# Selective-scan layer on 8 cores: the end state of a chunk copied by POOL ahead of its product instead of by VectorE

## The chip, the cores and the metric

The kernel runs on the 8 cores of one Trainium2 chip. Each core executes the same program on its own share of the batch, and the cores exchange nothing. The time is device microseconds (us) of the slowest core. The kernel before takes 1100.07 us, the median of three runs (1099.84 to 1102.12).

Engines are named as in the profile: PE is TensorE, DVE is VectorE, ACT is ScalarE, POOL is GpSimd and SP is the queue that issues the DMAs.

## The reference

The input `u` is 32 x 1024 x 512 in fp32. A layer norm without weights is followed by a selective scan and a linear layer with fp8 rounding, and both are added to the input:

```python
xn = layernorm(x)                                   # x: (32, 1024, 512)
x_dbl = xn @ W_x.T                                  # 64 + 16 + 16 columns
delta_r, Bm, Cm = split(x_dbl, [64, 80])
delta = softplus(delta_r @ W_dt.T + b_dt)           # (b, l, 512)
A_bar = exp(delta[..., None] * -exp(log_A))         # (b, l, 512, 16)
b_el  = delta[..., None] * Bm[:, :, None, :] * xn[..., None]
h[l]  = A_bar[l] * h[l-1] + b_el[l]                 # scan over l, h[-1] = 0
y     = einsum('bldn,bln->bld', h, Cm) + xn * D_param
out   = x + y + fake_fp8(xn) @ fake_fp8(weight).T + bias
```

`fake_fp8` rounds to e4m3 with one scale for the whole tensor, so every core first reads all of `u` to find the largest value.

## The kernel before, in words

The program has two parts. Until about 318 us a prologue reads all of `u`, forms the statistics and the scales, and prepares the first chunk. Then come eight chunks, numbered 0 to 7, of 512 positions (L = 512) of one sequence each. Two chunks make one sequence: an even chunk (q == 0) starts its scans from 0, the odd one after it (q == 1) from the state at the last position of the even one.

A chunk is worked through in 16 steps, one for each state index n, and a step has four units c, one for each block of 128 of the 512 inner channels. A slot is n * 4 + c. For each unit ACT makes `avals` (A_bar, line 593) and one quarter of `bT` (delta * x * B, line 517), PE transposes `bT` into a PSUM bank `BP` (line 1065, two banks), and DVE scans both into `h` (line 872). When two units of a step are scanned, POOL multiplies that half of `h` in place by C (line 440, "product" below; P0 is the one for units 0 and 1, P1 that for units 2 and 3). Three steps later PE adds all of the step's products into the PSUM banks `Y` (`add_up`, line 1026). `h` has five buffers, one for a step.

Between the units the next chunk is prepared, by tables of slots. Of these the text names: on DVE `power` (line 823), `step` at slot 14 (line 830, one TENSOR_SCALAR over 128 x 2048 bf16, in place in SBUF) and `take_Y` at slots 9 to 12 (line 835, which waits for the chunk before to be added up whole); on POOL `add_delta` after steps 7 and 9 (line 410), `round_up` after steps 11 and 12 (line 416) and `round_back` after steps 13 and 14 (line 422), and in chunk 0 four more roundings after steps 0 to 3; on PE the projections at slots 8, 10, 12 and 14 (line 956) and `pre0` at slot 17 (line 944).

Each engine works its own queue in the order of the code, and semaphores tie them together. `scan_done` counts scans, `prod_done` products, `sum_done` added units, `state_saved` saved half states.

The scans of an even chunk leave the last position of `h` for the odd chunk. It has to be saved before POOL multiplies `h` by C. In the kernel before DVE does that: `save_state` (line 842) is a TENSOR_REDUCE over one element, from two units of `h` to `state[:, n]`, 128 x 2 numbers. It waits for the scans by `scan_done`. The half of units 0 and 1 is saved behind scan c = 2, that of units 2 and 3 behind scan c = 0 of the next step, so POOL, which in an even chunk waits for `state_saved`, starts a product one scan later than `scan_done` would let it.

Of the kernel before, what the change touches and what calls it, by code (L numbers as in the profile page):

```python
# [8 lines left out]
ALU = mybir.AluOpType  # L9
ACT = mybir.ActivationFunctionType  # L10
AX_X = mybir.AxisListType.X

P = 128
NC = 4
CORES = 8
L = NC * P
D = 512
NS = 16
# [3 lines left out]
NH = 5  # L22
# [101 lines left out]
def build(nc, u, W_x, W_dt, b_dt, log_A, D_param, weight, bias, out):  # L124
# [15 lines left out]
    with ExitStack() as ctx:  # L140
        def sb(name, shape, dt=F32):
            return ctx.enter_context(nc.sbuf_tensor(name, shape, dt))
# [4 lines left out]
        def sem(name):  # L147
            return ctx.enter_context(nc.semaphore(name))
# [21 lines left out]
        h = sb("h", [P, NH, NC, L])  # L170
        crep = sb("crep", [P, NCREP, L])
        state = sb("state", [P, NS, NC])
# [117 lines left out]
        scan_done = sem("scan_done")  # L290
# [3 lines left out]
        state_saved = sem("state_saved")  # L294
# [11 lines left out]
        def wait(eng, s, value):  # L306

            if value > 0:
                eng.wait_ge(s, value)
# [78 lines left out]
        @block.gpsimd  # L388
        def _(pool):
            g = nc.gpsimd  # L390


            g.memset(ident[:, :], 0.0)
            g.memset(stats, 0.0)
            g.memset(minus_share, -1.0 / D)
            g.memset(WdtT[:, :], 0.0)
            g.memset(dbl[:, :], 1.0)
            g.memset(ones, 1.0).then_inc(zeroed, 1)
            pool.wait_ge(zeroed, 1)
            g.affine_select(out=ident[:, :], in_=ident[:, :], compare_op=ALU.not_equal, fill=1.0, base=0,  # L400
                            pattern=[[-1, P]], channel_multiplier=1).then_inc(consts_ready, 1)

            halves_of = [slice(0, NC // 2), slice(NC // 2, NC)]

            def add_delta(Q, q, half):

                cs = halves_of[half]
                pool.wait_ge(sums_ready, NC * Q + 2 * half + 2)
                pool.wait_ge(lost_ready, NC * Q + 2 * half + 2)
                g.tensor_tensor(delta[:, q, cs], soft[:, cs], lost[:, cs], ALU.subtract).then_inc(delta_ready, 1)  # L410

            def round_up(Q, q, half):

                cs = halves_of[half]
                pool.wait_ge(step_ready, Q + 1)
                g.tensor_tensor(shift[:, cs], xnT[:, q, cs], xq[:, q, cs], ALU.add).then_inc(shifted, 1)

            def round_back(Q, q, half):

                cs = halves_of[half]  # L420
                pool.wait_ge(shifted, 2 * Q + half + 1)
                g.tensor_tensor(xq[:, q, cs], shift[:, cs], xq[:, q, cs], ALU.subtract).then_inc(xq_ready, 1)

            stages = {stage.__name__: stage for stage in (add_delta, round_up, round_back)}


            for half in range(2):
                add_delta(0, 0, half)

            def body(kind, K, q):  # L430
                for n in range(NS):
                    step = K * NS + n
                    pool.wait_ge(crep_loaded[step % NCREP], 16 * (step // NCREP + 1))
                    for half, cs in enumerate(halves_of):
                        hn = h[:, step % NH, cs]
                        if q == 0:
                            pool.wait_ge(state_saved, 2 * (K // 2 * NS + n) + half + 1)
                        else:
                            pool.wait_ge(scan_done, NC * step + 2 * half + 2)
                        g.tensor_tensor(hn, hn, crep[:, step % NCREP].unsqueeze(1).to_broadcast([P, NC // 2, L]),  # L440
                                        ALU.mult).then_inc(prod_done, 1)
                    if kind == "first" and n in POOL_FIRST:
                        stage, half = POOL_FIRST[n]
                        stages[stage](0, 0, half)
                    if kind != "last" and n in POOL_AT:
                        stage, half = POOL_AT[n]
                        stages[stage](K + 1, 1 - q, half)

            for_chunks(pool, body)

        @block.scalar
# [159 lines left out]
        def _(dve):  # L611
            v = nc.vector
# [222 lines left out]
                v.scalar_tensor_tensor(xt[:, Q % NX, i], Y[i][:, :], scales[:, 5:6], xt[:, Q % NX, i],  # L835
                                       ALU.mult, ALU.add).then_inc(y_taken, 1)

            def save_state(K, n, half):

                cs = slice(half * NC // 2, half * NC // 2 + NC // 2)  # L840
                dve.wait_ge(scan_done, NC * (K * NS + n) + 2 * half + 2)
                v.tensor_reduce(state[:, n, cs], h[:, (K * NS + n) % NH, cs, L - 1:L], AX_X,  # L842
                                ALU.max).then_inc(state_saved, 1)

            for c in range(NC):
                ins = v.tensor_scalar(diagD[:, c], ident[:, :], Dcol[:, c:c + 1], scales[:, 3:4], ALU.mult, ALU.mult)
            ins.then_inc(diagD_ready, 1)
# [11 lines left out]
            def body(kind, K, q):  # L859
                for n in range(NS):  # L860
                    for c in range(NC):
                        unit = K * (NS * NC) + n * NC + c
                        slot = n * NC + c
                        if kind != "first" and slot in TAKE_AT:
                            take_Y(K - 1, TAKE_AT.index(slot))
                        if c == 0:

                            wait(dve, sum_done, (K * NS + n - NH + 1) * NC)
                        dve.wait_ge(a_ready, unit + 1)
                        dve.wait_ge(b_ready, unit + 1)  # L870
                        initial = 0.0 if q == 0 else state[:, n, c:c + 1]
                        v.tensor_tensor_scan(h[:, (K * NS + n) % NH, c], avals[:, n % 2, c], BP[unit % NBP][:, :],  # L872
                                             initial, ALU.mult, ALU.add).then_inc(scan_done, 1)
                        if q == 0 and c == 2:
                            save_state(K, n, 0)
                        if q == 0 and c == 0 and n:
                            save_state(K, n - 1, 1)
                        if q == 1 and c == 0 and n == 0:
                            save_state(K - 1, NS - 1, 1)
                        if kind != "last":  # L880
                            for name in now(DVE_AT, slot):
                                what, i = parts(name)
                                if what == "sum":
                                    add_log(kind, K, K + 1, 1 - q, i)
                                elif what == "lost":
                                    lose_one(kind, K, K + 1, i)
                                elif what == "turn":
                                    times_x(kind, K, K + 1, 1 - q, i)
                                elif what == "power":
                                    power(kind, K, K + 1, 1 - q, i)  # L890
                                else:
                                    step(K + 1, 1 - q)
# [224 lines left out]
```

## Time and profile before

| what | us |
|---|---|
| median of 3 runs | 1100.07 |
| the profiled execution | 1104.2 |
| its span, from first to last instruction (core 2, the slowest) | 1102.4 |
| spans of the 8 cores | 1092.5 to 1102.4 |
| DVE busy | 997.1 (90%) |
| ACT busy | 925.7 (84%) |
| PE busy | 883.6 (80%) |
| POOL busy | 709.7 (64%) |
| POOL products, line 440, 256 of them | 603.3 |
| state reduces, line 842, 128 of them | 16.5 |

Durations on DVE, ACT and POOL overlap their neighbours a little: the next instruction of an engine may start shortly before the one ahead of it ends in the record, so the time an instruction adds to a row of others is the distance of the starts, not its duration. A row "x4" of a timeline is four instructions of one kind that follow each other.

### The profile page before, as it was taken

Reading aid. Unit: us, or ns where it says so; the run is one execution under the profiler, and the core shown is the slowest. Engines: PE = TensorE matmul, PEld = TensorE weight load, DVE = VectorE, ACT = ScalarE, POOL = GpSimd, SP = SyncE. Lnnn points to the kernel's source line nnn. Section 1 sums busy time; section 2 is a strip of 40 time slices with the busy share of each in tenths; the row PEclk is TensorE's granted clock in tenths of the full one; section 3 lists DMA queues with packets and bytes.
Section 4 is the critical chain, followed back from the end, with each engine's and each line's share of the span. In section 5 each row is a group of like instructions: output and inputs, shape, how many; then the busy total and the mean of one; then the engine's idle time right before and its main releaser. Section 6 shows DMA issues by size and latency. Waiting matters only on the chain.

```text
span 1102.4 us, 17484 instructions; the slowest of 8 cores (1092.5 to 1102.4 us)
## 1 busy us (share of the span) xinstructions
PE 883.6 (80%) x6107; PEld 741.5 (67%) x6107; DVE 997.1 (90%) x1299; ACT 925.7 (84%) x1751; POOL 709.7 (64%) x315
## 2 busy tenths in 40 slices
PE   3697679893558887888889878888987888897997
PEld 3696678893246676677667666766766676776875
DVE  4999999999779899889989988998998899889987
ACT  1768857775479999899999979999997999999884
POOL 1000000000049899699979978997997799799996
PEclk9859866665769999999999999999999999999999
DMA  8999989993101211231331132113113211311311
GB/s 241 258 277 300 311 253 278 264 278 110 30 10 39 78 45 51 70 88 40 82 83 48 44 82 78 39 51 123 39 42 84 79 48 44 83 39 40 96 59 58
DMA packets 63245, 120.25 MB, mean 109 GB/s; under 512 B 5075, under 2 KB 5075, under 8 KB 63158
## 3 DMA queue, kind: packets, MB, share of 16 engines
q1 hardware_dynamic: 63158, 119.13, 37.4%
q8 instruction: 49, 0.80, 0.3%
q14 instruction: 38, 0.31, 0.1%
HBM read 110.47 MB, written 8.65 MB: 108 GB/s over the span
## 4 chain that ended last, share of the span: by engine, by line
PE 35%; ACT 26%; DVE 20%; issue 9%; DMA 6%; POOL 3%; SPq 0%; DVEq 0%; POOLq 0%; ACTq 0%
PE BP L1065 11%; ACT bT L517 10%; ACT avals L593 9%; PE Y L1026 7%; DVE h L872 6%; PE Y L984 5%; DVE xt L659 3%; DMA h<-in_L_attn_u 3%; PE Y L1043 2%; PE M L944 2%; POOL h L440 2%; DMA work<-in_L_attn_u 2%; DVE xnT L659 2%; PE BP L994 2%; DVE soft L800 2%
## 5 line engine op out<-in xcount | busy, mean ns | idle before, releaser
L440 POOL TENSOR_TENSOR h<-h,crep 128x1024 f32<-128x1024 f32 x256 | 603.3, 2391 | 83.8 <-DVE state L842 47.8
L1065 PE MATMUL BP<-ident,bT 128*128 128x128 f32 x2048 | 327.7, 283 | 99.9 <-DVE h L872 49.5
L517 ACT ACTIVATE bT<-duT,BT 128x512 f32<-128x512 f32 x512 | 363.8, 711 | 36.0 <-PE BP L1065 28.9
L1065 PEld LDWEIGHTS BP<-ident,bT 128*128 128x128 f32 x2048 | 229.8, 142 | 199.1 <-DVE h L872 107.4
L593 ACT ACTIVATE avals<-delta,Aneg 128x512 f32<-128x512 f32 x512 | 363.0, 710 | 0.0
L872 DVE TENSOR_TENSOR_SCAN h<-avals,state,BP 128x512 f32<-128x512 f32 x256 | 314.3, 1266 | 30.0 <-PE BP L1065 15.0
L872 DVE TENSOR_TENSOR_SCAN h<-avals,BP 128x512 f32<-128x512 f32 x256 | 304.7, 1211 | 35.7 <-ACT avals L593 23.6
L1026 PE MATMUL Y<-ident,h 128*128 128x128 f32 x2048 | 307.9, 274 | 2.8 <-POOL h L440 2.8
L1026 PEld LDWEIGHTS Y<-ident,h 128*128 128x128 f32 x2048 | 241.3, 141 | 3.5 <-POOL h L440 3.5
L410 POOL TENSOR_TENSOR delta<-soft,work 128x1024 f32<-128x1024 f32 x16 | 38.8, 2427 | 299.7 <-DVE work L808 299.7
L994 PEld LDWEIGHTS BP<-duT,h 128*128 128x128 f32 x384 | 69.0, 263 | 10.1 <-ACT h L533 10.1
L994 PE MATMUL BP<-duT,h 128*128 128x2 f32 x384 | 66.2, 289 | 5.7 <-ACT h L533 4.7
L984 PE MATMUL Y<-ident,avals 128*128 128x128 f32 x312 | 54.9, 344 | 16.8 <-DMA avals<-in_L_attn_u 16.7
L984 PE MATMUL Y<-ident,work 128*128 128x128 f32 x312 | 57.6, 357 | 12.2 <-DMA work<-in_L_attn_u 12.2
L659 DVE TENSOR_TENSOR_SCAN xt<-delta 128x256 f32<-128x256 f32 x96 | 60.6, 672 | 2.1 <-ACT delta L549 1.2
L540 ACT ACTIVATE bT<-BP 128x3 f32<-128x3 f32 x64 | 10.7, 167 | 61.1 <-PE BP L994 60.9
L984 PEld LDWEIGHTS Y<-ident,avals 128*128 128x128 f32 x312 | 48.8, 185 | 17.8 <-DMA avals<-in_L_attn_u 17.8
L984 PEld LDWEIGHTS Y<-ident,work 128*128 128x128 f32 x312 | 52.1, 194 | 12.9 <-DMA work<-in_L_attn_u 12.9
L932 PE MATMUL M<-ident,xn 128*128 128x128 f32 x128 | 22.2, 308 | 24.9 <-ACT xn L469 17.8
L533 ACT ACTIVATE h<-Y 128x384 f32<-128x384 f32 x64 | 30.1, 470 | 11.7 <-PE Y L984 11.7
L984 PE MATMUL Y<-ident,h 128*128 128x128 f32 x144 | 28.3, 372 | 9.7 <-DMA h<-in_L_attn_u 9.6
L932 PEld LDWEIGHTS M<-ident,xn 128*128 128x128 f32 x128 | 16.4, 158 | 28.7 <-issue 26.8
(161 smaller groups left out, 1052.6 us busy)
## 6 DMA issues: line engine op xcount, KB each, us to landing
crep<-c_rows SPq DMA_DIRECT2D x128, 256.0 KB, 3.2
work<-in_L_attn_u SPq DMA_DIRECT2D x26, 1024.0 KB, 8.1
avals<-in_L_attn_u SPq DMA_DIRECT2D x26, 1024.0 KB, 8.3
h<-in_L_attn_u SPq DMA_DIRECT2D x12, 1024.0 KB, 8.3
xt<-in_L_attn_u SPq DMA_DIRECT2D x8, 1024.0 KB, 7.9
out<-xt SPq DMA_DIRECT2D x8, 1024.0 KB, 7.0
h<-in_L_ffn_weight SPq DMA_DIRECT2D x1, 1024.0 KB
c_rows<-dbl SPq DMA_DIRECT2D x8, 32.0 KB, 7.1
```

Source lines behind the costliest of these rows:

```text
L410: g.tensor_tensor(delta[:, q, cs], soft[:, cs], lost[:, cs], ALU.subtract).then_inc(delta_ready, 1)
L440: g.tensor_tensor(hn, hn, crep[:, step % NCREP].unsqueeze(1).to_broadcast([P, NC // 2, L]), ALU.mult).then_inc(prod_done, 1)
L517: ins = a.activation(bT[:, s % 2, i], duT[:, q, i], ACT.Copy, scale=BT[:, q, i, n:n + 1])
L533: a.activation(folds[:, b % 2, columns], Y[b % NC][:, columns], ACT.Copy).then_inc(folds_copied, 1)
L593: a.activation(avals[:, n % 2, c], delta[:, q, c], ACT.Exp, scale=Aneg[:, c, n:n + 1]).then_inc(a_ready, 1)
L659: return v.tensor_tensor_scan(out, x[:, 0:D // 2], x[:, D // 2:D], start, op, op)
L872: v.tensor_tensor_scan(h[:, (K * NS + n) % NH, c], avals[:, n % 2, c], BP[unit % NBP][:, :], initial, ALU.mult, ALU.add).then_inc(scan_don ...
L932: last = t.transpose(bank[:, j * P:(j + 1) * P], xn[:, j, i * P:(i + 1) * P], ident[:, :])
L984: last = t.matmul(Y[b % NC][:, k * P:(k + 1) * P], landing[b % LANDINGS][:, tile, c * P:(c + 1) * P], ident[:, :], is_transpose=True, star ...
L994: last = t.matmul(BP[b % 2][:, 2 * k:2 * k + 2], folds[:, b % 2, k * P:(k + 1) * P], minus_share, start=True, stop=True)
L1026: last = t.matmul(Y[i][:, c * P:(c + 1) * P], blocks[:, c, i * P:(i + 1) * P], ident[:, :], is_transpose=True, start=(first and c == 0), s ...
L1065: last = t.transpose(BP[unit % NBP][:, j * P:(j + 1) * P], bT[:, buffer, j, c * P:(c + 1) * P], ident[:, :])
```

## The change

In an even chunk POOL now copies the last position of a half of `h` to `state` itself, directly in front of the product of that half. It waits for `scan_done` first, in even and odd chunks alike, then copies, then waits for its own copy (`state_saved`), then multiplies. DVE's `save_state` and its three calls are gone. In odd chunks DVE waits for `state_saved` before the scans of units 0 and 2, since another engine now writes what they read.

```diff
                     for half, cs in enumerate(halves_of):
                         hn = h[:, step % NH, cs]
+                        pool.wait_ge(scan_done, NC * step + 2 * half + 2)
                         if q == 0:
+                            g.tensor_copy(state[:, n, cs].unsqueeze(2), hn[:, :, L - 1:L]).then_inc(state_saved, 1)
                             pool.wait_ge(state_saved, 2 * (K // 2 * NS + n) + half + 1)
-                        else:
-                            pool.wait_ge(scan_done, NC * step + 2 * half + 2)
                         g.tensor_tensor(hn, hn, crep[:, step % NCREP].unsqueeze(1).to_broadcast([P, NC // 2, L]),
                                         ALU.mult).then_inc(prod_done, 1)
...
-            def save_state(K, n, half):
-
-                cs = slice(half * NC // 2, half * NC // 2 + NC // 2)
-                dve.wait_ge(scan_done, NC * (K * NS + n) + 2 * half + 2)
-                v.tensor_reduce(state[:, n, cs], h[:, (K * NS + n) % NH, cs, L - 1:L], AX_X,
-                                ALU.max).then_inc(state_saved, 1)
-
...
                         dve.wait_ge(a_ready, unit + 1)
                         dve.wait_ge(b_ready, unit + 1)
+                        if q == 1 and c % 2 == 0:
+                            dve.wait_ge(state_saved, 2 * (K // 2 * NS + n) + c // 2 + 1)
                         initial = 0.0 if q == 0 else state[:, n, c:c + 1]
                         v.tensor_tensor_scan(h[:, (K * NS + n) % NH, c], avals[:, n % 2, c], BP[unit % NBP][:, :],
                                              initial, ALU.mult, ALU.add).then_inc(scan_done, 1)
-                        if q == 0 and c == 2:
-                            save_state(K, n, 0)
-                        if q == 0 and c == 0 and n:
-                            save_state(K, n - 1, 1)
-                        if q == 1 and c == 0 and n == 0:
-                            save_state(K - 1, NS - 1, 1)
```

On POOL, in step 1 of chunk 0 (L440 is the product, L416 `round_up`), the kernel before has:

```order
L440 TENSOR_TENSOR h<-h,crep 128x1024 [waits state_saved,crep_loaded1]
L440 TENSOR_TENSOR h<-h,crep 128x1024 [waits state_saved]
L416 TENSOR_TENSOR work<-xnT,xq 128x1024 [waits step_ready]
L440 TENSOR_TENSOR h<-h,crep 128x1024 [waits state_saved,crep_loaded2]
```

and the changed one, whose rows here begin with the copy of its second half:

```order
L438 COPY state<-h 128x2 [waits scan_done]
L440 TENSOR_TENSOR h<-h,crep 128x1024 [waits state_saved]
L416 TENSOR_TENSOR work<-xnT,xq 128x1024 [waits step_ready]
L438 COPY state<-h 128x2 [waits scan_done,crep_loaded2]
L440 TENSOR_TENSOR h<-h,crep 128x1024 [waits state_saved]
L438 COPY state<-h 128x2 [waits scan_done]
L440 TENSOR_TENSOR h<-h,crep 128x1024 [waits state_saved]
```

Every product of an even chunk has a copy of its own ahead of it and waits for that copy, where it waited for DVE.

On DVE, around slot 14 of an even chunk (L872 the scan, L835 `take_Y`, L842 the state, L830 `step`), the kernel before has:

```order
L872 SCALAR_TENSOR_TENSOR h<-avals,BP 128x512
L842 TENSOR_REDUCE state<-h 128x2
L835 SCALAR_TENSOR_TENSOR xt<-Y,scales,xt 128x512
L872 SCALAR_TENSOR_TENSOR h<-avals,BP 128x512
L835 SCALAR_TENSOR_TENSOR xt<-Y,scales,xt 128x512
L872 SCALAR_TENSOR_TENSOR h<-avals,BP 128x512
L842 TENSOR_REDUCE state<-h 128x2
L872 SCALAR_TENSOR_TENSOR h<-avals,BP 128x512 x2
L842 TENSOR_REDUCE state<-h 128x2
L830 TENSOR_SCALAR xq<-xq 128x2048
```

and the changed one, with the scan now on line 867:

```order
L835 SCALAR_TENSOR_TENSOR xt<-Y,scales,xt 128x512
L867 SCALAR_TENSOR_TENSOR h<-avals,BP 128x512
L835 SCALAR_TENSOR_TENSOR xt<-Y,scales,xt 128x512
L867 SCALAR_TENSOR_TENSOR h<-avals,BP 128x512 x3
L830 TENSOR_SCALAR xq<-xq 128x2048
L867 SCALAR_TENSOR_TENSOR h<-avals,BP 128x512 x7
```

The reduces are gone from between the scans, and `step` stands directly behind the scan of slot 14.

## Rows read from the trace of the kernel before

**Rows 1.** The page: the span, and part 1, busy time of each engine.

```profile
span 1102.4 us, 17484 instructions; the slowest of 8 cores (1092.5 to 1102.4 us)
PE 883.6 (80%) x6107; PEld 741.5 (67%) x6107; DVE 997.1 (90%) x1299; ACT 925.7 (84%) x1751; POOL 709.7 (64%) x315
```

**Rows 2.** Groups by line: count, busy us, mean ns, idle before, releasers.

```profile
L440 POOL TENSOR_TENSOR h<-h,crep 128x1024 f32<-128x1024 f32 x256 | 603.3, 2391 | 83.8 <-DVE state L842 47.8 <-DVE h L872 35.6
...
L842 DVE TENSOR_REDUCE state<-h 128x2 f32<-128x2 f32 x128 | 16.5, 129 | 0.0
```

**Rows 3.** Busy time by stretch: chunk 2 (even), chunk 3 (odd).

```profile
516.00:612.00 96.00, 82.82 (x616) 67.09 (x615) 88.35 (x116) 92.51 (x155) 86.26 (x38) 1.00 0.25 67
612.00:714.00 102.00, 84.99 (x621) 68.73 (x620) 93.47 (x88) 93.17 (x156) 90.39 (x40) 0.98 0.22 63
```

**Rows 4.** Timeline of DVE, chunk 2, slots 12 to 16: start, us, instruction.

```profile
536.84 0.13 DVE L842 TENSOR_REDUCE state<-h 128x2 f32<-128x2 f32 x1
536.89 2.32 DVE L872 TENSOR_TENSOR_SCAN h<-avals,BP 128x512 f32<-128x512 f32 x2
539.12 0.13 DVE L842 TENSOR_REDUCE state<-h 128x2 f32<-128x2 f32 x1
539.17 0.79 DVE L830 TENSOR_SCALAR xq<-xq 128x2048 bf16<-128x2048 bf16 x1
539.88 2.32 DVE L872 TENSOR_TENSOR_SCAN h<-avals,BP 128x512 f32<-128x512 f32 x2
```

**Rows 5.** Timeline of POOL, chunk 2, steps 1 to 4.

```profile
526.75 9.36 POOL L440 TENSOR_TENSOR h<-h,crep 128x1024 f32<-128x1024 f32 x4
537.04 7.64 POOL L440 TENSOR_TENSOR h<-h,crep 128x1024 f32<-128x1024 f32 x3 [0.94 <-DVE state L842]
```

**Rows 6.** Chain that ended last, chunk 2, behind slot 15: start, us, what.

```profile
541.14 0.66 PE BP L1065 x4
```

**Rows 7.** Timeline of DVE, chunk 3, slot 14.

```profile
635.77 3.82 DVE L830 TENSOR_SCALAR xq<-xq 128x2048 bf16<-128x2048 bf16 x1
```

**Rows 8.** Timeline of POOL, chunk 3, steps 1 to 3.

```profile
629.66 9.38 POOL L440 TENSOR_TENSOR h<-h,crep 128x1024 f32<-128x1024 f32 x4
640.86 2.36 POOL L440 TENSOR_TENSOR h<-h,crep 128x1024 f32<-128x1024 f32 x1 [1.82 <-DVE h L872]
```

**Rows 9.** Timeline of PE, chunk 3, slot 16.

```profile
640.84 1.12 PE L1065 MATMUL BP<-ident,bT 128*128 128x128 f32 x4 [3.57 <-DVE h L872]
```

**Rows 10.** Timeline of POOL at the program's start.

```profile
2.20 0.10 POOL L395 MEMSET duT<- 128x2 f32 x1
...
3.15 0.21 POOL L398 MEMSET duT<- 128x128 f32 x1
3.60 0.29 POOL L400 TENSOR_SCALAR_AFFINE_SELECT ident<-ident 128x128 f32<-128x128 f32 x1 [0.24 <-POOL duT L398]
```

**Rows 11.** Timeline of DVE, chunk 2, scan c = 3 of step 9.

```profile
578.32 1.21 DVE L872 TENSOR_TENSOR_SCAN h<-avals,BP 128x512 f32<-128x512 f32 x1
```

**Rows 12.** Timeline of POOL, chunk 2: P1 of step 9; step 15 and the next P0.

```profile
581.69 2.37 POOL L440 TENSOR_TENSOR h<-h,crep 128x1024 f32<-128x1024 f32 x1 [0.78 <-DVE state L842]
...
618.01 7.09 POOL L440 TENSOR_TENSOR h<-h,crep 128x1024 f32<-128x1024 f32 x3
```

**Rows 13.** Timeline of PE, chunk 3, slot 8: adding step 15 of chunk 2, then the projection.

```profile
623.27 0.60 PE L1026 MATMUL Y<-ident,h 128*128 128x128 f32 x4
624.51 1.07 PE L956 MATMUL M<-xnT,WxT 128*96 128x512 f32 x2 [0.65 <-ACT xnT L481]
```

**Rows 14.** Chain that ended last, chunks 6 and 7: P1 of step 15.

```profile
1016.17 2.42 POOL h L440
...
1018.63 0.67 PE Y L1026 x4
```

**Rows 15.** Timeline of DVE, chunk 7, slot 9.

```profile
1019.33 0.75 DVE L835 SCALAR_TENSOR_TENSOR xt<-Y,scales,xt 128x512 f32<-128x512 f32 x1 [1.10 <-PE Y L1026]
```

**Rows 16.** Timeline of DVE, chunk 0, slot 14.

```profile
340.19 1.97 DVE L830 TENSOR_SCALAR xq<-xq 128x2048 bf16<-128x2048 bf16 x1
```

## The prediction

> **What bounds the kernel now.** I read the page first [rows 1]: DVE is busy for 90% of the span, ACT for 84%, POOL for 64%. That looks like a kernel in which every instruction taken from DVE pays. It is an average over a prologue in which POOL has nothing to do, so the second view is the busy time by chunk [rows 3]. In even chunk 2 ACT is busy for 92.5 of 96 us and DVE for 88.4; in odd chunk 3 both for about 93 of 102 us. POOL is busy for 86 of 96 and 90 of 102 us. So three engines run close together, the removed reduces sit in the even chunks, where ACT is the fuller one, and POOL, to which the copies go, has about 10 us to spare in a chunk, part of it in places where it waits for a state (47.8 us in all) [rows 2].
>
> The third view is the timelines around two places where one engine holds the others.
>
> First, `step` (line 830) at slot 14. It takes 0.79 us in chunk 2 [rows 4], but 3.82 us in chunk 3 [rows 7] and 1.97 us in chunk 0 [rows 16]. In chunks 2 and 3 a POOL instruction is under way when it starts, and it ends 0.55 us after one ends: in chunk 2 P1 of step 2 ends at 537.04 + 2.37 = 539.41 [rows 5], `step` at 539.96; in chunk 3 POOL's last of four ends at 629.66 + 9.38 = 639.04 [rows 8], `step` at 639.59. This is a lock between the two engines, and what DVE pays depends on where POOL stands. It is on the path: PE waits 3.57 us behind it in chunk 3 [rows 9], and in chunk 2 the chain goes through the scan of slot 15 behind it to PE [rows 6].
>
> Second, the end of chunk 6. POOL's last product ends at 1016.17 + 2.42 = 1018.59, PE adds it at 1018.63 [rows 14], and DVE's `take_Y` waits 1.10 us for PE [rows 15]. From there to the end DVE is passed on late by whatever POOL is late.
>
> **What the change removes.** 4 even chunks x 16 steps x 2 halves = 128 reduces, 129 ns each, 16.5 us of DVE in the records [rows 2]. They overlap their neighbours: the reduce at 539.12 moves the next start to 539.17, so one costs about 0.05 us, and all of them 128 x 0.05 = 6.4 us where DVE is the bound. Mostly it isn't: behind slot 15 of an even chunk ACT and PE set the pace. On the path are some four reduces a chunk ahead of slot 14, 0.2 us, and there the lock decides (below).
>
> It also removes POOL's wait for them. P1 of step 9 in chunk 2 starts at 581.69 [rows 12], though its scan ended at 578.32 + 1.21 = 579.53 [rows 11]. With about 0.08 us for the semaphore it could start at 579.61: 2.08 us of POOL time come back there. Earlier waits of POOL matter less, since it reaches step 9 with nothing queued either way.
>
> **What it adds.** 128 copies on POOL, each with a wait for its own end ahead of the product. The trace has no such copy. Cost c of one, from below: the smallest POOL instruction, a memset of 128 x 2, takes 0.10, and PE picked up a POOL semaphore 0.04 us after [rows 10, 14], so 0.14. From above: the affine select over 128 x 128 takes 0.29 and started 0.24 after the memset it waited for [rows 10], so 0.53, surely too much, as it has 64 times the elements and more set-up in its gap. In between: it takes 0.08 us more than the memset of the same tile, which I read as the price of reading, so 0.10 + 0.08 + 0.05 for the semaphore = **0.23 us**. I take that, since the copy is nearest to the small memset, and keep 0.14 and 0.53 for the range.
>
> [...]
>
> The new waits of DVE in odd chunks are for copies made a chunk earlier; some 96 us, far more than POOL lags, so they cost nothing. Three more edits need no sum: the scan wait in odd chunks is the old one, no DMA is issued or moved, and the C rows that SP loads are still needed three steps later.
>
> **The sum, at c = 0.23.**
>
> POOL at the end of an even chunk: from P1 of step 9 to P1 of step 15 it runs without a gap (two products a step at a distance of 2.33 us, by rows 8, with the rounding and `add_delta` between them), and 13 copies fall there. It ends 13 x 0.23 - 2.08 = 0.9 us later. Call this the lag.
>
> Chunk 7: the lag goes into `take_Y` in full: **+0.9**.
>
> Chunks 1, 3, 5, first at slot 8: P1 of step 15 ends about 0.5 us before PE adds it (618.01 + 7.09 less one product of 2.37 = 622.73, PE at 623.27) [rows 12, 13], and PE then waits 0.65 us for ACT anyway. A lag up to 1.1 us is hidden. Then slot 14: POOL is still working off its queue, so the product for which `step` waits ends 0.9 us later: 3 x 0.9 = **+2.7**.
>
> Chunks 2, 4, 6, slot 14: POOL comes out of the odd chunk with a queue, so its fourth product in the row of four starts at 526.75 + 3 x 2.33 = 533.74 [rows 5], plus five copies. P1 of step 2 no longer waits 0.94 us for a state: 533.74 + 2.33 + 6 x 0.23 = 537.45, its end 539.82. A copy (0.18, overlapping by 0.04) is queued behind it, then `step` gets its turn: 539.96 + 0.55 = 540.5 instead of 539.96. **+0.5** each, 3 x 0.5 = **+1.5**. The saved reduces only bring `step` to the lock earlier.
>
> Chunk 0, slot 14: POOL has no queue from before, its products start earlier, and `step` may come free up to 0.9 us sooner, of which PE's transposes let through a part: **-0.3**.
>
> Together 0.9 + 2.7 + 1.5 - 0.3 = +4.8 us, 0.4%. The profiled execution takes 1104.2 us (span 1102.4 and 1.8 around it) and would take 1109.0; it lies 0.4% above the median, so for a median of runs 1100.07 + 4.8 = **1104.9 us**.
>
> On the lock the Trainium skill (SBUF — State Buffer, § Who interferes with whom) says that a DVE instruction in a two-port mode and a POOL instruction block each other, and that the one issued first gets the ports for all of its run. Chunk 2 agrees (0.79 us). In chunk 3 `step` starts at 635.77, ahead of the product that starts at about 636.65, and still waits for it [rows 7, 8]; so either "first" is when an instruction is queued, or something else decides. If it were the start, as the rule's words have it, the second rival below would hold.
>
> **The rivals.**
>
> *DVE is the bound after all* (faster). The reduces are worth their distance everywhere, POOL swallows the copies in its idle time: 128 x 0.05 = 6.4 us less some, about 1095. For it: 90% on DVE, and 10 us idle on POOL a chunk. Against it: the copies cost 13 x c in a stretch where POOL has no idle time.
>
> *An earlier turn at the lock* (faster, just). In chunk 3 `step` ends behind the second POOL product. With POOL 0.9 us later the product under way ends at 636.7 + 0.9 = 637.6, and if `step` gets its turn there, it ends at 638.2, 1.4 us before 639.59. Then the odd chunks give 3 x -1.4 = -4.2 instead of +2.7: a sum of -2.1, 1098.0. For it: chunk 0, where 1.97 us [rows 16] is less than a whole product of 2.37 and its own 0.55, so `step` had the first turn there. Against it: all three odd chunks went the other way.
>
> *Cheap copies* (no change). At c = 0.17 the lag is 0.1, and chunks 2, 4, 6 give 0.1 each: in all +0.5, 1100.6. At 0.14: -1.7.
>
> *Dear copies* (slower still). At c = 0.35 the lag is 2.5 us: chunks 2, 4, 6 +1.2 each, the last chunk +2.5, the odd ones about +0.5 each, as `step` then meets another product: +7.3, 1107.4. It decides from 0.28 up.
>
> **How the numbers follow.** Forecast 0.42, DVE the bound 0.10, earlier turn 0.15, cheap copies 0.17, dear copies 0.16. The measurement of this kernel tells about 0.2%, 2.2 us, from no change. Slower: most of the forecast (the point is c = 0.19) and all of the dear ones, 0.52. No change: most of the cheap ones, half of the earlier turn and a little of the forecast, 0.26. Faster: DVE the bound, the other half, the cheapest copies, 0.22. The forecast's own range is 1102 to 1107 (c from 0.19 to 0.27). The range that is to hold 8 times in 10 takes in the earlier turn and the dear copies: 1096.5 to 1109. Beyond it lie the full gain of the reduces and a copy near 0.53.
>
> **What would show it.** In the profile after: the distance from one product to the next in the last steps of an even chunk is 2.33 + c, 2.56 us if I am right. `step` takes longer in chunks 2, 4 and 6 (about 1.5 us), and in 1, 3 and 5 about 4.7 us. P1 of step 9 starts 1.9 us earlier against its scan. In chunk 7 DVE waits about 2 us for PE at slot 9 or has lost as much just before. DVE is busy for 16.5 us less but for the longer `step`. I am wrong if a copy costs under 0.17 us, if `step` in the odd chunks gets shorter, or if the even chunks end earlier than before.

## The result: 0.35% faster, where a loss of 0.4% was forecast

| | before | after |
|---|---|---|
| median of 17 runs each, us | 1101.12 | 1096.83 |
| all runs, us | 1099.84 to 1103.71 | 1093.18 to 1103.15 |
| profiled execution, us | 1104.2 | 1100.06 |
| span of the slowest core | 1102.4 | 1098.3 |
| spans of the 8 cores, mean | 1098.2 | 1089.4 |

The ratio is 0.9965, with a 95% interval from 0.9951 to 0.9978. That is 4.3 us less for the slowest core. The mean core of the profiled executions gained 8.8 us; 2.7 us of that lie in the prologue, which the change does not touch, and 6.2 in the chunks. Over all executions with a span for each core the mean core takes 1096.6 us before (25 executions) and 1089.8 after (17), 6.8 us less. One core stands apart:

```profile
core 2: 1084.3 us, clock 0.941
core 3: 1098.3 us, clock 0.909
```

These are two rows of the list of cores of the changed kernel: span and mean granted clock. Core 3 was the slowest core in 11 of the 17 runs, and over the 17 it takes 1095.0 us on average where the others take 1088.2 to 1089.9. Before the change no core stands out (1096.0 to 1097.1). What is different on core 3 is told below.

The page after, span, part 1, and the groups of the product and the copy (part 5):

```profile
span 1098.3 us, 17548 instructions; the slowest of 8 cores (1084.3 to 1098.3 us)
PE 879.8 (80%) x6107; PEld 741.2 (67%) x6107; DVE 989.4 (90%) x1171; ACT 927.2 (84%) x1751; POOL 731.1 (67%) x443
L440 POOL TENSOR_TENSOR h<-h,crep 128x1024 f32<-128x1024 f32 x256 | 603.8, 2372 | 40.3 <-DVE h L867 30.0
L438 POOL COPY state<-h 128x2 f32<-128x2 f32 x128 | 25.4, 198 | 23.5 <-DVE h L867 23.5
```

Against [rows 1] DVE has 128 instructions and 7.7 us less to do, POOL 21.4 us more. The products wait 40.3 us instead of 83.8 [rows 2]: the 47.8 us for DVE's state are gone. In their place stand 25.4 us of copies, 23.5 us in which copies wait for a scan, and some 10 us between a copy and its product. These rows don't say where the 4.3 us come from. That shows only by chunk.

### Where the time went, chunk by chunk

The table has the time from the first scan of a chunk to the first scan of the next, read from the starts of the scans (chunk 7: to the end of its last scan), and in brackets how long `step` took in that chunk. Before, most cores are alike; after, there are two kinds.

| chunk | before, core 2 | after, core 2 | after, core 3 |
|---|---|---|---|
| 0 | 96.34 (1.97) | 95.61 (2.09) | 95.65 (1.20) |
| 1 | 101.54 (3.75) | 96.87 (0.67) | 100.46 (2.83) |
| 2 | 96.24 (0.79) | 96.69 (1.40) | 96.72 (1.33) |
| 3 | 101.66 (3.82) | 99.17 (2.60) | 103.03 (4.82) |
| 4 | 96.24 (0.78) | 96.70 (1.41) | 96.71 (1.34) |
| 5 | 101.68 (3.80) | 96.86 (0.67) | 100.48 (2.81) |
| 6 | 94.98 (0.78) | 94.84 (1.47) | 94.73 (1.33) |
| 7 | 84.7 | 87.1 | 87.0 |

Chunks 2 and 4 lose 0.46 us each, and chunks 6 and 7 together 2.2; chunk 0 differs from core to core. The odd ones gain 4.7, 2.5 and 4.8 us on core 2; cores 1 and 4 to 7 are like it after the change. Core 3 gains about 1.1 each in chunks 1 and 5 and loses 1.4 in chunk 3. Core 0 is mixed: 96.89, 102.90 and 96.87. From the first scan to the last, core 2 goes from 773.4 to 763.8 us, core 3 from 773.2 to 774.8. The prologue ahead of it ends at 310 to 318 us before and 310 to 315 after, and differs by core: on core 3 it ends at 312.9 after, 2.8 us sooner than before, which is why even that core has a shorter span.

So the gain lies in the odd chunks, and there in one instruction's luck at the lock: `step` at slot 14. Core 2, DVE's timeline in chunk 1 (start and duration in us), and below it in chunk 3:

```profile
428.78 0.67 DVE L830 TENSOR_SCALAR xq<-xq 128x2048 bf16<-128x2048 bf16 x1
...
622.69 2.60 DVE L830 TENSOR_SCALAR xq<-xq 128x2048 bf16<-128x2048 bf16 x1
```

and POOL's of the same core at the same two places:

```profile
426.47 2.37 POOL L440 TENSOR_TENSOR h<-h,crep 128x1024 f32<-128x1024 f32 x1
...
428.79 2.88 POOL L440 TENSOR_TENSOR h<-h,crep 128x1024 f32<-128x1024 f32 x1
...
622.36 2.38 POOL L440 TENSOR_TENSOR h<-h,crep 128x1024 f32<-128x1024 f32 x1
...
624.68 2.82 POOL L440 TENSOR_TENSOR h<-h,crep 128x1024 f32<-128x1024 f32 x1
```

In chunk 1 `step` starts at the seam between two products, the point where one ends and the next begins. It takes its bare 0.67 us, and the product behind it 2.88 instead of 2.37: now POOL pays. In chunk 3 `step` starts 0.33 us into P1 of step 2, ends 0.55 us after it (624.74 to 625.29), and P0 of step 3 is held for 0.45 us.

Core 3, in chunks 1 and 3:

```profile
431.93 2.83 DVE L830 TENSOR_SCALAR xq<-xq 128x2048 bf16<-128x2048 bf16 x1
...
629.46 4.82 DVE L830 TENSOR_SCALAR xq<-xq 128x2048 bf16<-128x2048 bf16 x1
```

```profile
431.86 2.35 POOL L440 TENSOR_TENSOR h<-h,crep 128x1024 f32<-128x1024 f32 x1
...
434.17 2.80 POOL L440 TENSOR_TENSOR h<-h,crep 128x1024 f32<-128x1024 f32 x1
...
629.01 2.41 POOL L440 TENSOR_TENSOR h<-h,crep 128x1024 f32<-128x1024 f32 x1
...
631.33 2.40 POOL L440 TENSOR_TENSOR h<-h,crep 128x1024 f32<-128x1024 f32 x1
```

In chunk 1 it comes 0.07 us behind the start of a product and waits for the whole of it. In chunk 3 it comes 0.45 us into one and waits for that and the next, as all cores did in every odd chunk before.

### What TensorE's clock adds

A shorter `step` does not explain the whole gain: in chunk 1 of core 2 it got 3.1 us shorter (3.75 to 0.67), and the chunk 4.7. The rest is in PE's rows. While `step` waits, PE idles 3.57 us [rows 9], and then its granted clock stands at the lower of its two levels, 1.2 instead of 2.4 GHz. The four transposes of [rows 9] take 1.12 us, where they take 0.66 in [rows 6]. Chunk 3 of the kernel before, behind the wait, on core 2 and on core 5 (stretch and length; busy time and count of PE, PEld, DVE, ACT and POOL; granted clock, DMA share, GB/s):

```profile
640.84:644.28 3.44, 3.44 (x11) 2.34 (x12) 2.40 (x2) 0.00 (x0) 3.15 (x2) 0.51 0.04 7
634.94:638.38 3.44, 3.44 (x26) 2.91 (x27) 3.23 (x3) 1.45 (x3) 3.37 (x2) 1.00 0.01 2
```

On core 5 PE had idled as long (3.50 us) and the clock did not fall. Its chunk 3 takes 99.95 us with a `step` of 3.76, core 2's takes 101.66 with one of 3.82. The same holds in chunk 3 of core 7 and chunk 1 of core 0 (100.00 and 99.97 us, no fall). A chunk with a `step` of 0.67 takes 96.88 us in the same kernel (the earlier hold, below). So `step`'s wait costs a chunk its own 3.1 us, and the fall of the clock behind it some 1.65 more. After the change the clock falls in no odd chunk of core 2, and in all three of core 3. What decides whether it falls after such a wait, these traces don't show.

### The profile page after: what moved, and what is told of

Read it like the earlier page. It is cut to its first block, busy times and chain, and to the rows that moved or that the text cites. A ratio compares the mean times of both kernels' runs of the same rounds, so it can differ in the third digit from the quotient of the medians.

```text
span 1098.3 us, 17548 instructions; the slowest of 8 cores (1084.3 to 1098.3 us)
## 1 busy us (share of the span) xinstructions
PE 879.8 (80%) x6107; PEld 741.2 (67%) x6107; DVE 989.4 (90%) x1171; ACT 927.2 (84%) x1751; POOL 731.1 (67%) x443
## 4 chain that ended last, share of the span: by engine, by line
PE 29%; DVE 24%; ACT 21%; POOL 15%; issue 7%; DMA 2%; SPq 0%; DVEq 0%; POOLq 0%; ACTq 0%
POOL h L440 12%; PE BP L1054 9%; ACT bT L517 8%; ACT avals L593 8%; DVE xt L659 7%; PE Y L1015 5%; DVE h L867 5%; DVE xnT L659 4%; PE Y L973 4%; PE M L933 2%; DVE bT L679 2%; DVE soft L800 2%; PE Y L1032 2%; DMA work<-in_L_attn_u 2%; POOL xq L422 2%
## 5 line engine op out<-in xcount | busy, mean ns | idle before, releaser
L440 POOL TENSOR_TENSOR h<-h,crep 128x1024 f32<-128x1024 f32 x256 | 603.8, 2372 | 40.3 <-DVE h L867 30.0
L1015 PE MATMUL Y<-ident,h 128*128 128x128 f32 x2048 | 308.1, 274 | 5.9 <-POOL h L440 5.9
L438 POOL COPY state<-h 128x2 f32<-128x2 f32 x128 | 25.4, 198 | 23.5 <-DVE h L867 23.5
```

Of the source, the lines that this page charges most:

```text
L1015: last = t.matmul(Y[i][:, c * P:(c + 1) * P], blocks[:, c, i * P:(i + 1) * P], ident[:, :], is_transpose=True, start=(first and c == 0), s ...
```

## The experiments

My theory after this comparison: (A) the gain is `step`'s turn at the lock in the odd chunks, changed because the copies move POOL's products; the copies as such make the kernel slower. The rival (B): the gain is DVE's relief from 128 reduces, worth up to 6.4 us. A second question is what the copies cost and where. The experiments ran in three sets, and the kernel before, run beside them, had medians of 1101.55, 1100.95 and 1101.94 us; so a difference between runs of different sets can be wrong by 1 us.

### Hold the product until `step` is through

Both kernels, with POOL told to let `step` go first, at P0 of step 3:

```diff
                         hn = h[:, step % NH, cs]
+                        if kind != "last" and n == 3 and half == 0:
+                            pool.wait_ge(step_ready, K + 2)
```

> The kernel before, with one wait more: POOL holds the product P0 of step 3 back until DVE's step (line 830, slot 14) is done, so that step can only meet the product ahead of it. Lock theory (the time went down because step got an earlier turn between POOL's products in the odd chunks): step in chunks 1, 3, 5 takes 1.5 us instead of 3.8, these chunks get 2.4 to 4.7 us shorter each, the time is 1087 to 1094 us with no copy on POOL and every reduce still on DVE. Relief theory (the time went down because DVE lost 128 reduces and POOL no longer waits for them): about as before, 1101, at best 1099.

Measured: 1091.4 us, ratio 0.9907 (0.9885 to 0.993). `step` takes 1.40 to 1.55 us in every odd chunk, and these last 97.7 us instead of 101.6. One wait on POOL in the *old* kernel thus gives more than twice what the change gives.

> The changed kernel with the same extra wait. Lock theory: what was luck of each core becomes the rule, step never takes over 1.6 us in a chunk after the first, all odd chunks last 97 to 99 us on all cores; 1088 to 1093 us, faster than the changed kernel (1096.8), but 2 to 5 us slower than the kernel before with this wait, as the copies make POOL late at the end of the even chunks (0.5 us in chunks 2, 4, 6 and 2.3 in chunk 7). Relief theory: about 4 us faster than the kernel before with this wait.

Measured: 1094.32 us, 0.9931 (0.9907 to 0.9955). It is 2.9 us slower than the old kernel with the same hold (2.8 on the mean core of all runs). The part on `step` was wrong: with the copies P1 of step 2 stands at slot 14 in chunk 3, and a hold at the product behind it comes one too late. The slowest core, line of `step`, minimum/median/maximum in ns of its eight:

```profile
L832 DVE TENSOR_SCALAR xq<-xq x8: 666/1774/2870, 304.8 to 924.0; 128x2048 bf16<-128x2048 bf16 x8
```

The 2870 is chunk 5 on core 5 (100.45 us for that chunk); chunk 3 has 2.54 to 2.64 on all cores.

### No `step`, no lock

`step` of the chunks is left out in both:

```diff
-                                    step(K + 1, 1 - q)
+                                    dve.wait_ge(power_ready, NC * (K + 1) + NC)
+                                    dve.sem_inc(step_ready, 1)
```

> The kernel before without step (line 830) in the chunks: DVE only signals it, so the fp8 rounding of chunks 1 to 7 is left out. It takes the lock away, and with it 0.8 to 3.8 us of DVE a chunk. Lock theory: 3 x 4.7 us from the odd chunks and 0.5 to 1 from the even ones, 1083 to 1088. Relief theory: the records of step alone, 7 x 0.7 = 5 us, 1096.

Measured: 1084.92 us, 0.9848 (0.9823 to 0.9872). Odd chunks take 96.74 us, chunks 2 and 4 96.06, chunk 6 94.8 and chunk 7 84.7 on most cores. `step` with the lock thus costs the kernel before 16 us, of which 3 x 4.9 are in the odd chunks, a third of that by the clock.

> The changed kernel without step (line 830) in the chunks, the fp8 rounding of chunks 1 to 7 left out. The pair with the kernel before without step shows the copies and reduces without the lock. Lock theory: 1 to 4 us slower than its pair (POOL late into chunk 7, nothing to win elsewhere). Relief theory: 3 to 5 us faster than its pair.

Measured: 1087.0 us, 0.9864 (0.984 to 0.9888): **2.1 us slower** than the old kernel without `step`. The intervals of the two runs overlap, but the mean core of all runs says the same (1080.8 and 1082.8), and so do both pairs with a hold. This decides between the theories. With no lock for `step` to lose, the change costs time. Chunk 6 takes 94.1 us and chunk 7 87.05 on five cores and 87.75 on three, together 1.6 or 2.3 more than in the pair above. Of the others chunk 3 is longer, 97.1, and on three cores chunk 1, 97.2 to 97.3.

### What the reduces and the copies cost without the lock

Neither (no reduces, no copies, no waits for the state, no `step`; the odd chunks start from zero), and then both (the copies, and on DVE the 128 reduces again, now of a constant tile):

```diff
-                            g.tensor_copy(state[:, n, cs].unsqueeze(2), hn[:, :, L - 1:L]).then_inc(state_saved, 1)
-                            pool.wait_ge(state_saved, 2 * (K // 2 * NS + n) + half + 1)
```
```diff
+                v.tensor_reduce(spare_state[:, n, cs], ident[:, 0:2].unsqueeze(2), AX_X, ALU.max)
```

> Neither the reduces of DVE nor the copies of POOL, POOL waits for the scans alone, and no step in the chunks: the odd chunks start from zero and the fp8 rounding of chunks 1 to 7 is left out. With no lock left, this is what a state saved for nothing would be worth, beside the two runs without step (1084.9 with reduces, 1087.0 with copies). Lock theory: the reduces are worth 2 us at most, nearly all of it in the last two chunks, where POOL is now early: 1082.5 to 1084.5. Relief theory: 4 us and more below 1084.9.

> The changed kernel without step, with DVE's 128 reduces back as instructions that read a constant tile and write a spare one, behind the same scans, while POOL copies as before; the fp8 rounding of chunks 1 to 7 is left out. It adds only DVE's part to the run without step of the changed kernel (1087.0). Lock theory: the reduces cost nothing where ACT sets the pace, 1087 to 1088. Relief theory: 128 x 0.05 = 6 us more, 1092 or above.

Measured: 1083.41 us (0.9841, 0.9826 to 0.9855) and 1088.2 us (0.9884, 0.9869 to 0.9898). Against the 1084.92 of reduces alone and the 1087.0 of copies alone, the reduces are worth 1.5 us when nothing takes their place, which also frees POOL from waiting for them, and 1.2 us when only DVE's work is added to the copies; the copies cost 3.6 us. The mean core of all runs has 2.3, 0.6 and 4.3 us for the same three. B's 6.4 us is refuted by all of these: DVE's work on the reduces, 16.5 us in its records, weighs at most a tenth of that.

### The hold one product earlier

```diff
+                        if kind != "last" and (n, half) == ((3, 0) if q == 0 else (2, 1)):
+                            pool.wait_ge(step_ready, K + 2)
```

> The kernel before with POOL held back for step one product earlier in the odd chunks (before P1 of step 2 instead of P0 of step 3), where step then finds POOL idle. Lock theory: step takes 0.6 us there instead of 1.5, the odd chunks 96.8 us instead of 97.7: 1091.4 - 3 x 0.9 = 1088.7. Against it: POOL loses 2 us a chunk, and if that matters the time stays at 1091 or rises.

Measured: 1088.18 us, 0.9882 (0.9867 to 0.9896). The line of `step` on the slowest core, and who waited for it (us in total, times):

```profile
L832 DVE TENSOR_SCALAR xq<-xq x8: 667/786/2712, 306.1 to 920.2; 128x2048 bf16<-128x2048 bf16 x8
...
  POOL h L442: 8.7, 6
```

`step` takes 0.67 us in the odd chunks and 0.79 in chunks 2, 4 and 6 (the 2712 is the one in the prologue). POOL waits 8.7 us for it in six chunks and catches up. An odd chunk takes 96.88 us.

> The changed kernel with the same earlier hold in the odd chunks. Lock theory: the step of chunk 3 falls from 2.6 to 0.7 us, all odd chunks last 96.9 us, no core misses its turn: 1094.3 - 2.2 - 1 = 1091, and 2 to 3 us slower than the kernel before with the same hold. Relief theory: faster than it.

Measured: 1090.17 us, 0.9901 (0.9885 to 0.9918). No core loses a turn in an odd chunk any more, all spans lie between 1083.4 and 1088.4, and the changed kernel is again 2.0 us *slower* than the old one treated alike.

### A dearer save and none at all

First two copies in a row, each with its wait, about 0.5 us together:

```diff
                         if q == 0:
+                            g.tensor_copy(spare_state[:, n, cs].unsqueeze(2), hn[:, :, L - 1:L]).then_inc(spare_saved, 1)
+                            pool.wait_ge(spare_saved, 2 * (K // 2 * NS + n) + half + 1)
                             g.tensor_copy(state[:, n, cs].unsqueeze(2), hn[:, :, L - 1:L]).then_inc(state_saved, 1)
```

> The changed kernel with each copy made twice, one after the other, the first into a spare tile and waited for, so the cost of a copy goes from 0.26 to 0.53 us and POOL ends an even chunk 3.4 us later still. Lock theory: step in the even chunks 6 x 0.26 = 1.6 us longer (3 us in all), in the odd chunks it meets another product and takes some other time, 0.7 to 3.9 us, the same for all cores of a chunk or nearly so; chunks 6 and 7 together 13 x 0.26 = 3.4 us longer: 6 us over the changed kernel, 1103, and up to 1115 where the turn in the odd chunks is lost. Relief theory: POOL has room for it, 1097 to 1099.

Measured: 1111.31 us, 1.0093 (1.0076 to 1.011). In chunks 2, 4 and 6 `step` takes 0.67 us on seven cores, where a longer one was expected: it has slid past a product again, and chunks 2 and 4 take 96.0 us. The cost is elsewhere. Span and one row of the waits (us in total, times, longest):

```profile
span 1109.2 us, 17660 instructions; the slowest of 8 cores (1101.6 to 1109.2 us)
```

```profile
PEld Y L1019 <- POOL h L444: 27.2, 13, 3.5
```

POOL has become so late that PE waits 27.2 us for products (3.5 in the kernel before), the odd chunks take 101 to 105 us though their `step` takes only 1.0 in most, and chunk 7 takes 91 to 92 us instead of 84.7.

Then no save at all, with `step` and lock in place (the odd chunks start from zero):

> Neither reduces nor copies, step and its lock kept, nobody held back; the odd chunks start from zero. POOL is 2 us earlier than in the kernel before. Lock theory: step of an odd chunk meets P0 of step 3 with nothing queued behind it and takes 1.9 us instead of 3.8, so these chunks last 98 us; with the last two chunks 2 us shorter 1101 - 3 x 3.5 - 2 = 1088.5, though the same kernel without step gained only 1.5 us from it. Relief theory: 128 x 0.05 = 6 us, 1095.

Measured: 1097.09 us, 0.9958 (0.9943 to 0.9973). The odd chunks do what was expected, `step` 1.97 and 98.2 us. The sum does not. POOL no longer waits for a state in the even chunks either, its products stand elsewhere there too, and `step` takes 2.2 to 2.4 us instead of 0.79; chunks 2 and 4 go from 96.24 to 97.55 us. In chunk 2 three cores take 98.8 with the same `step`: there the granted clock falls behind it, and on the others it does not. I had thought of one of the two kinds of chunk only. A kernel with neither reduces nor copies is thus no faster than the changed one.

### The last two chunks, and a better version

The copies' loss in chunks 6 and 7 by itself: the changed kernel with the earlier hold, and chunk 6 alone saved by DVE's reduces, as before the change.

```diff
-                        if q == 0:
+                        if q == 0 and K != chunks - 2:
                             g.tensor_copy(state[:, n, cs].unsqueeze(2), hn[:, :, L - 1:L]).then_inc(state_saved, 1)
```

> The changed kernel with POOL held back for step (the earlier hold in odd chunks), and chunk 6 alone saved by DVE's reduces as in the kernel before. If the copies' price is POOL's lateness going into chunk 7, this takes it away: chunks 6 and 7 are 2 us shorter, 1090.2 - 2 = 1088.2. If the price lies in the copies anywhere, it falls by a quarter of the 2 us that part the two kernels, 1089.7.

Measured: 1088.79 us, 0.9886 (0.9872 to 0.9901), 1.4 us less than with copies there. Chunks 6 and 7 together take 180.5 us on most cores instead of 181.8; the old kernel with the hold has 179.7. Less came back than the 2 us expected, but of the 2.0 us between the two kernels most is lost at this one place.

Last, from the old kernel with the earlier hold, the second half of step 9 saved right behind its own last scan and not behind the first scan of step 10:

```diff
-                        if q == 0 and c == 0 and n:
+                        if q == 0 and c == 0 and n and n != 10:
                             save_state(K, n - 1, 1)
+                        if q == 0 and c == 3 and n == 9:
+                            save_state(K, n, 1)
```

> The kernel before with the earlier hold, and the second half of step 9 saved right behind its own scan instead of one scan later. POOL starts its gapless run of the last steps 1 to 2 us sooner and is that much earlier in chunk 7, where DVE waits 1.1 us for it: 1088.2 - 1 = 1087.2. If POOL's end of chunk 6 isn't what chunk 7 waits for, 1088.2 or slightly above, as the reduce now waits for its scan.

Measured: **1085.68 us**, 0.9853 (0.9838 to 0.9867), 1.5% under the kernel before and the fastest here that does the whole work. It takes back POOL's wait for the state at step 9 [rows 11, 12] without paying for a copy: chunk 7 takes 83.9 us on core 2, against 84.7 to 85.3 on the cores of the run with the hold alone. That is some 1 us of the 2.5 between their medians; their intervals touch, so the rest may be chance. Core 2, chunks 1 to 3 (stretch and length; busy time of PE, PEld, DVE, ACT and POOL; granted clock, DMA share, GB/s):

```profile
405.50:502.40 96.90, 83.02 (x618) 67.35 (x617) 90.11 (x87) 92.88 (x155) 89.08 (x40) 1.00 0.22 66
502.40:598.60 96.20, 83.03 (x618) 67.29 (x617) 88.55 (x116) 92.73 (x155) 86.73 (x38) 1.00 0.23 67
598.60:695.50 96.90, 83.03 (x618) 67.33 (x617) 90.10 (x87) 92.88 (x155) 89.06 (x40) 1.00 0.22 66
```

Odd and even chunks are now alike and stand close to ACT's 92.8 us; in [rows 3] the odd one took 102.0.

## Why the prediction was wrong, step by step

**The bound: right.** Three engines run close together, and both the lock at slot 14 and POOL's lag at the end of chunk 6 were the places that decided. As work of DVE the reduces are worth about 1 us, near the 0.2 us for each of four chunks named there, and *DVE the bound after all* falls.

**The cost of a copy: 0.23 forecast, 0.24 to 0.27 measured.** Core 3, POOL in chunk 2:

```profile
583.45 2.39 POOL L440 TENSOR_TENSOR h<-h,crep 128x1024 f32<-128x1024 f32 x1
585.76 0.20 POOL L438 COPY state<-h 128x2 f32<-128x2 f32 x1
586.05 2.37 POOL L440 TENSOR_TENSOR h<-h,crep 128x1024 f32<-128x1024 f32 x1
```

From product to product it is 2.60 us here and 2.57 to 2.60 in the last steps of a chunk, less the 2.33 without a copy. The copy is a median 0.186 us, and the next product starts about 0.08 us behind its end; that last gap, which I had put at 0.05, is the larger part of the miss.

**The lag at the end of an even chunk: right in kind, too small.** P1 of step 15 in chunk 2 started 8.24 us after its scan before, and 9.64 after on core 3: 1.4 late, against 0.9 by my c. The 2.08 us that were to come back at P1 of step 9 did not all come: it started 2.16 us after its scan before and 0.65 after, 1.5 sooner. POOL had no product queued there before, but now it was still on P0 of step 9. The copies behind it then add 2.9. On the way into chunks 1 and 5 it stays hidden, as said (with the earlier hold these take 96.88 us with and without copies; chunk 3 takes 97.24 with them), and it is paid at the end. Chunk 7 on core 3, DVE (idle time ahead, and what ended it, in square brackets):

```profile
1015.09 0.75 DVE L835 SCALAR_TENSOR_TENSOR xt<-Y,scales,xt 128x512 f32<-128x512 f32 x1 [0.72 <-PE Y L1015]
```

The wait for PE is shorter here than the "about 2 us" I had named as the mark, since scans ahead of it had waited already. In chunks 6 and 7 together the loss is 2.1 to 2.2 us, where the terms "chunk 7" and "chunk 6" had 1.4. Counted from the first scan of chunk 6, P1 of step 15 starts at 104.3 us before and at 106.0 to 106.2 after; this lateness of 1.75 to 1.95 us is nearly all of the loss, and 0.2 to 0.4 stay unexplained.

**Chunks 2, 4 and 6, slot 14: right.** `step` was to take about 1.5 us and takes 1.3 to 1.5; chunks 2 and 4 are longer by 0.46 us for a forecast 0.5. Chunk 6 by itself is 0.2 us shorter and is counted with chunk 7 above. Core 3, POOL and DVE in chunk 2:

```profile
530.28 2.36 POOL L440 TENSOR_TENSOR h<-h,crep 128x1024 f32<-128x1024 f32 x1
532.57 0.66 POOL L438 COPY state<-h 128x2 f32<-128x2 f32 x1
533.31 2.37 POOL L440 TENSOR_TENSOR h<-h,crep 128x1024 f32<-128x1024 f32 x1
```

```profile
531.86 1.33 DVE L830 TENSOR_SCALAR xq<-xq 128x2048 bf16<-128x2048 bf16 x1
```

Here a copy, not a product, is queued behind the product under way. `step` gets its turn at 532.64 and ends at 533.19; the copy takes 0.66 instead of 0.19.

**Chunk 0: -0.3 forecast.** Core 2 has -0.7, cores 4 and 6 have +1.3: in this chunk `step` meets POOL at a place of its own on each core (0.80 to 2.55 us before, 1.20 to 2.52 after).

**Chunks 1, 3, 5, slot 14: the step that failed.** The prediction has it as "POOL is still working off its queue, so the product for which `step` waits ends 0.9 us later: 3 x 0.9 = +2.7". It took for granted that `step` goes on waiting for P0 of step 3. A product is only 2.33 us long, so a shift of 1.4 us decides in front of which one it comes through. In the kernel before, P1 of step 2 began 1.5 us ahead of `step`. After, on most cores it begins 0.33 us ahead in chunk 3, and in chunks 1 and 5 P0 of step 2 ends as `step` comes. Seven cores have a `step` of 0.67 us in chunks 1 and 5, six of them one of 2.6 in chunk 3, where +0.9 had been put down for each. It was also the prediction's own sign of being wrong that `step` gets shorter in the odd chunks. With -12 instead of +2.7, 5 of it by the clock, the sum on core 2 is about -9.5.

The rival *an earlier turn at the lock* had the mechanism, and it was given 0.15. Its size was wrong: it let `step` out behind P1 of step 2, at 2.4 us (met in chunk 3, at 2.6), and priced that at 1.4, `step`'s own time. The chunk got back 2.5, since the clock no longer fell behind it. The 1.12 us of [rows 9] beside the 0.66 of [rows 6] had shown that fall, and no term of the sum held it. That `step` might pay nothing, with POOL paying 0.5 us instead, wasn't thought of. What I had against it, "all three odd chunks went the other way", was no evidence: three odd chunks with the same timing are one observation. Its own price was the warning: a shift of 0.9 us swung the forecast by 6.9 us, so it needed the distance from `step` to each seam for every shift in the range, and not one term taken as given.

**Why only 4.3 us of the 9.5 arrive.** The time is the slowest core's. In chunks 1 and 5 `step` comes within some 0.1 us of a seam, and a core that misses it pays 3.6 us a time, as core 3 does twice, and 3.9 in chunk 3. 2.2 of the 3.6 are the longer `step`; behind it the clock falls again. The chunks can be read in one execution only, but core 3's 1095.0 us over all 17 says that it misses often. The runs of the changed kernel spread over 10 us, those of the kernel before over 4, which such misses would explain. Why it is core 3 isn't shown. With the hold at step 3 it no longer stands out (1089.6, the others 1088.2 to 1089.3).

**What stays open.** With another product queued behind the one under way, `step` got its turn after the first where that one had begun 0.07 to 0.13 us earlier (core 3, chunks 1 and 5), 0.33 to 0.38 (chunk 3 of six cores) or 1.9 to 2.2 (the run with two copies; in the kernel before, chunk 2 [rows 4, 5]). It waited through one more at 0.36 us (core 0), 0.44 and 1.4 to 1.5. So the distance alone doesn't decide. With a copy queued behind, or in chunk 0, it got the first turn in every case traced. What decides I can't say; runs with one product queued behind another, at different offsets, would be needed. The Trainium skill (SBUF — State Buffer, § Who interferes with whom) has the one issued first take the ports for all of its run, and the trace agrees with that at the two seams shown above: 0.01 us ahead of the product `step` goes first, and 0.07 us behind the start of a product costs the whole product. On five other cores the records don't settle it: in chunk 1 the product starts 0.02 to 0.05 us ahead of `step`, which still takes 0.67. By start times it disagrees where a queued product overtakes a `step` that had waited longer: `step` since 629.46, the product at 631.33.

## What to carry to other kernels

Where two engines share a lock, the price of a change is not the time it adds but which turn the blocked instruction gets: shift the other engine by less than one of its instructions, and the result may be several us either way. When the blocked instruction stands on TensorE's path, look at its clock too: here a wait of 3.1 us cost 4.7, because the granted clock fell behind it. Before forecasting, list for each meeting how far the waiting instruction stands from the nearest seam; a change that wins by it wins by luck, and a core that misses the seam sets the time. An explicit hold (one wait on the engine with slack, ahead of the instruction that would be in the way) gets the same gain safely: here 1.2% to the change's 0.35%, and with the state saved one scan earlier at step 9, 1.5%.

## What the runs showed of the hardware

- The lock has a price for both sides: `step` (128 x 2048 bf16, in place) takes 0.67 us bare, and when it waits it ends 0.55 us after the product it waited for; a product held by it takes 2.8 to 2.95 us instead of 2.37.
- A POOL copy of 128 x 2 fp32 takes 0.186 us, and with a wait for its own end it adds 0.24 to 0.27 us to a row of products. The VectorE reduce it replaces has 0.129 us in the record, and DVE's work on 128 of them was worth about 1 us of time.
- The same program meets the lock within less than 0.1 us of the same place on most cores: in chunk 1 `step` started 0.005 to 0.1 us before the end of P0 of step 2 on seven of them. The eighth, where it started 0.04 us after that end, has 100.46 us for the chunk where they have 96.87.
- PE idled 3.5 us behind the blocked `step`, and in 21 of 24 odd chunks of the kernel before the granted clock then fell to 1.2 GHz: in the next 3.44 us core 2 did 11 PE instructions, where core 5, at full clock, did 26. The fall cost the chunk some 1.65 us.
